# A transformer layer on one core: routed experts and the second shared half put into one block, a one-hot copy turned round, four DMA issues moved

## The chip, the cores and the metric

The kernel runs on one core of a Trainium2 chip. The metric is the device time of one execution in microseconds (us). The engines are TensorE (PE; its weight loads are shown as PEld), VectorE (DVE), ScalarE (ACT), GpSimd (POOL) and SyncE (SP); ACT, POOL and SP also issue DMAs. Each engine works through its own list of instructions in order and waits for others by semaphores.

## What is computed

The reference is one layer over 8 sequences of 1024 tokens with 256 features, in float32, with modulated norms. This is its core:

```
h = _layernorm(x) * (1 + ca) + sa
x = x + ga * linear_attention(h, W_qkv, W_out)
h = _layernorm(x) * (1 + cb) + sb
shared_out = (silu(h @ shared_gate_w) * (h @ shared_up_w)) @ shared_down_w
logits = h @ gate_w                        # 32 experts, width 512
xs = h * sigmoid(max(logits))              # each token goes to its best expert
routed_out = expert MLP of argmax(logits), applied to xs
x = x + gb * (shared_out + routed_out)
```

The 8192 tokens are 64 tiles of 128. Each token meets the shared MLP and one of 32 experts.

## The kernel before, in words

There are four blocks one after the other, `attention`, `shared_first`, `routed` and `shared_last` (called from `build`, lines 128 to 139). At the end of a block every engine waits for all others.

Products of full precision are made of three products of two parts each (`mm3`, line 87): a leading part (`_hi`), which ACT copies, and a remainder (`_lo`), which DVE or POOL subtracts.

`attention` leaves the rows after its norm in a DRAM tensor (`h2_rows`), except the last eight tiles, whose second norm is done in the next block.

`shared_first` (line 878) does the shared MLP for the first half of the tokens, 8 groups of 4 tiles, and beside it the routing for all. The order on each engine is written out by hand. SP loads the rows of group 0, the gate and up weights in four pieces, and the later rows. ACT (from line 1171) issues a load of two modulation rows and of the four down pieces of the shared weights, then does `norm2(0)` (two tiles of the last eight), the leading part of the first rows (`rows_lead(0)`, line 1175), of two gate/up pieces, `norm2(1)`, one down piece, a gate/up piece, then `split_by_expert(0)` (line 1149), another down piece, `norm2(2)`, the first silu and `h2T_copy(0)`. `split_by_expert` copies the one-hot rows of 56 tiles from tile order to expert order, so that DVE's scan (line 1360) can count each token's place within its expert; a second, small call does the last 8 tiles. POOL makes the remainders of the weights (`gu_rest`, line 1230, `dn_rest`, line 1234) and modulates the last eight tiles in pairs (`modulate`, lines 1240 and 1242). PE's order (from line 1088) is rows turned, gate/up product 0, first pair of the last eight tiles turned (`h2_transpose(0)`, line 1035), gate/up product 1, `logits(0)` (line 1043), `h2_transpose(1)`, down product 0, gate/up product 2, `logits(1)`, down product 1, and `turn(1)` (line 1002). Later POOL scatters the scaled rows of all tokens to slots in DRAM, sorted by expert (line 1277).

`routed` (line 1728) walks over slot tiles, 84 of them in this run, in rounds of four. ACT loads the rows and stores the results (lines 1919 and 1923), PE turns the rows (line 1861), multiplies by gate and up (`mm3`), turns the product (line 1887) and multiplies by down (line 1897); ACT copies the result to SBUF (line 1954). These steps run one tile apart. SP loads the weights of the experts one after the other and POOL splits them into two parts (lines 1842 and 1844). A last, short pass (`body(last_used + 1, False, True)`, line 1800) does the steps that are left of the last three tiles.

`shared_last` (line 1472) does the shared MLP for the second half, again 8 groups of 4 tiles, and adds up the output. SP loads rows (line 1547) and stores results; PE turns rows (line 1596) and does the products; ACT and DVE split the turned rows (lines 1654 and 1710); POOL gathers the routed results of four tiles of each half per group (lines 1577 and 1580) into one buffer for each half; DVE combines them (lines 1685 to 1704). In DVE's list the combination of the first half (`combine_early`, line 1685) stands directly ahead of the subtraction for the next group (line 1710).

Of the kernel before, what the change touches and what calls it, by code (L numbers as in the profile page):

```python
# [23 lines left out]
F32 = mybir.dt.float32  # L24
# [69 lines left out]
def build(nc, x_d, wqkv_d, wo_d, gate_d, sw_d, rw_d, c_d, wmod_d, out_d):  # L94
# [10 lines left out]
    with ExitStack() as whole:  # L105
# [30 lines left out]
        with ExitStack() as scope:  # L136
            routed(nc, scope, locals())
        with ExitStack() as scope:
            shared_last(nc, scope, locals())
# [738 lines left out]
def shared_first(nc, scope, g):  # L878
# [93 lines left out]
    with nc.Block() as block:  # L972
# [138 lines left out]
        def _(act):  # L1111
# [360 lines left out]
def shared_last(nc, scope, g):  # L1472

    X1, ident, slot_i = g["X1"], g["ident"], g["slot_i"]
    sw_hi, sw_lo, gb = g["sw_hi"], g["sw_lo"], g["gb"]
    h2_t, xs_d, ys_d, out_t = g["h2_t"], g["xs_d"], g["ys_d"], g["out_t"]
    spare = g["spare"]
# [4 lines left out]

    def sb(name, shape, dt=F32):
        return scope.enter_context(nc.sbuf_tensor(f"s_{name}", shape, dt))

    def sem(name):
        return spare.pop()

    def ps(name, shape):
        return scope.enter_context(nc.psum_tensor(f"s_{name}", shape, F32))

    rows = [sb(f"rows{n}", [P, G, E]) for n in range(2)]
    h_hi = [sb(f"h_hi{n}", [P, EC, G * P], F32R) for n in range(2)]
    h_lo = [sb(f"h_lo{n}", [P, EC, G * P], F32R) for n in range(2)]
    act_g = [sb(f"act_g{n}", [P, G * P]) for n in range(2)]
    prod = [sb(f"prod{n}", [P, G * P]) for n in range(2)]
    a_hi = [sb(f"a_hi{n}", [P, G * P], F32R) for n in range(2)]
    a_lo = [sb(f"a_lo{n}", [P, G * P], F32R) for n in range(2)]  # L1500
    gated = sb("gated", [P, G, E])
    pT = ps("pT", [P, EC, G * P])
    pG, pU = [ps(f"pG{n}", [P, 512]) for n in range(2)], [ps(f"pU{n}", [P, 512]) for n in range(2)]
    pY = ps("pY", [P, G, E])
    names = "turned hs_hi hs_lo gu_done silu_done mul_done ahi alo down_done y_out where_set"
    s = {n: sem(n) for n in names.split()}
    noted = g["noted"]
    rows_in = [sem(f"rows_in{n}") for n in range(2)]
    gu = lambda w, m, c, j: w[:, (m * EC + c) * I + j * P:(m * EC + c) * I + j * P + P]
    dn = lambda w, j: w[:, 2 * EC * I + j * E:2 * EC * I + (j + 1) * E]  # L1510

    got = [sb(f"got{n}", [P, G, E]) for n in range(2)]
    res = [sb(f"res{n}", [P, G, E]) for n in range(2)]
    where = [sb(f"where{n}", [P, 1], I32) for n in range(2 * G)]
    got_in, stored = [sem(f"got_in{n}") for n in range(2)], [sem(f"stored{n}") for n in range(2)]
    early_gated, early_done, y_gated, y_done = (sem(n) for n in ("early_gated", "early_done", "y_gated", "y_done"))

    def wait(eng, name, value):
        if not isinstance(value, int) or value > 0:
            eng.wait_ge(s[name], value)  # L1520

    def groups(b, n, per=1):

        return b * (2 * per) + (n + 1) * per

    def batches(eng, body):
        body(0, True, False)
        body(1, False, False)
        with eng.Fori(2, HB) as b:
            body(b, False, False)  # L1530
        body(HB, False, True)

    with nc.Block() as block:
        @block.sync
        def _(sp):
            def store(b, n):

                sp.wait_ge(early_done, groups(b, n))  # L1540
                sp.dma_start(out_t[:, bass.ds(b * TB + n * G, G), :], res[0][:, :, :]).then_inc(stored[0], 16)
                sp.wait_ge(y_done, groups(b, n))
                sp.dma_start(out_t[:, bass.ds((b + b0) * TB + n * G, G), :], res[1][:, :, :]).then_inc(stored[1], 16)

            def load(b, n):
                wait(sp, "turned", groups(b, n - 2))
                sp.dma_start(rows[n][:, :, :], h2_t[:, bass.ds((b + b0) * TB + n * G, G), :]).then_inc(rows_in[n], 16)

            def body(b, first=False, final=False):

                load(b, 1)
                if not first:
                    store(b - 1, 1)
                if not final:
                    load(b + 1, 0)
                store(b, 0)

            load(0, 0)
            body(0, first=True)
            with sp.Fori(1, HB - 1) as b:  # L1560
                body(b)
            body(HB - 1, final=True)
            store(HB - 1, 1)
            for n in range(2):
                sp.wait_ge(stored[n], 16 * NG)

        @block.gpsimd
        def _(pool):
            def group(b, n):

                for m, used in ((0, early_gated), (1, s["y_out"])):
                    if not isinstance(b, int) or b or n:
                        pool.wait_ge(used, groups(b, n - 1))
                        apart(pool, noted, b)
                    for t in range(G):
                        T = (b + m * HB) * TB + n * G + t
                        pool.tensor_copy(where[m * G + t][:, :], slot_i[:, bass.ds(T, 1)]).then_inc(s["where_set"], 1)  # L1577
                        pool.wait_ge(s["where_set"], groups(b, n - 1, 2 * G) + (m * G + t + 1))
                        apart(pool, noted, b)
                        pool.indirect_dma_start(out=got[m][:, t, :], out_offset=None, in_=ys_d,  # L1580
                                                in_offset=bass.IndirectOffsetOnAxis(ap=where[m * G + t][:, 0:1], axis=0)).then_inc(got_in[m], 16)

            for n in range(2):
                group(0, n)
            with pool.Fori(1, HB) as b:
                for n in range(2):
                    group(b, n)

        @block.tensor
        def _(pe):  # L1590
            def turn(b, n):
                pe.wait_ge(rows_in[n], b * 16 + 16)
                wait(pe, "hs_lo", groups(b, n - 1))
                for t in range(G):
                    for c in range(EC):
                        mm = pe.transpose(pT[:, c, t * P:t * P + P], rows[n][:, t, c * P:c * P + P], ident[:, :])  # L1596
                mm.then_inc(s["turned"], 1)

            def gate_up(b, n, j):
                k = j % 2  # L1600
                wait(pe, "hs_lo", groups(b, n))
                wait(pe, "mul_done", groups(b, n - 1, IC) + j - 1)
                for m, out in ((0, pG[k]), (1, pU[k])):
                    for c in range(EC):
                        mm = mm3(pe, out[:, :], (gu(sw_hi, m, c, j), gu(sw_lo, m, c, j)), (h_hi[n % 2][:, c, :], h_lo[n % 2][:, c, :]),
                                 c == 0, c == EC - 1)
                mm.then_inc(s["gu_done"], 1)

            def down(b, n, j):
                wait(pe, "alo", groups(b, n - 1, IC) + j + 1)  # L1610
                if j == 0:
                    wait(pe, "y_out", groups(b, n - 1))
                for t in range(G):
                    l = slice(t * P, t * P + P)
                    mm = mm3(pe, pY[:, t, :], (a_hi[j % 2][:, l], a_lo[j % 2][:, l]), (dn(sw_hi, j), dn(sw_lo, j)),
                             j == 0 and t % 2 == 0, j == IC - 1, skip_group_check=True)
                mm.then_inc(s["down_done"], 1)

            def body(b, first, last):
                for n in range(1 if last else 2):  # L1620
                    if not last:
                        turn(b, n)
                    if not first or n:
                        gate_up(b, n - 1, 3)
                        down(b, n - 1, 2)
                    if not last:
                        gate_up(b, n, 0)
# [393 lines left out]
```

## Time and profile before

| | us |
|---|---|
| median of 3 runs | 1474.88 |
| lowest and highest | 1471.99 and 1475.6 |
| the profiled execution | 1475.0 |
| its span, first to last instruction | 1473.4 |

PE is busy 1316.5 us of the span, 89%, with a mean granted clock of 0.961 of full speed; DVE, ACT and POOL are each busy about half the time. By the timeline, `shared_first` begins at 643.2 us, `routed` at 840.8 and `shared_last` at 1309.9. In a timeline row stand the start and the duration in us, the engine (or its DMA queue: ACTq, SPq), the line, the operation, what it writes and reads, and in brackets how long the engine was idle before it and what ended that.

### The profile page before, as it was taken

The page shows a single profiled execution, that of the slowest core. Times are in us where ns is not written, and L with a number is a line of the kernel's source. Part 1 is how long each engine was busy: PE and PEld are TensorE (multiplying, and loading weights), DVE is VectorE, ACT ScalarE, POOL GpSimd, SP SyncE. Part 2 cuts the span into 40 slices and gives each one's busy share as a digit, 9 for nine tenths or more (in the row PEclk, how much of TensorE's full clock was granted, in tenths as well). Part 3 has the DMA queues.
Part 4 walks back from the last instruction along what each step waited for, and adds up shares of the span by engine and source line. Part 5 has one row for each costly group of instructions (what it writes and reads, how often), then busy time and mean ns, then how long its engine had stood idle before and what let it go on. Part 6 is the DMA issues. An engine that isn't in the chain of part 4 may idle for free. (4 is left out here: it accounts for less than half of the span.)

```text
span 1473.4 us, 31692 instructions
## 1 busy us (share of the span) xinstructions
PE 1316.5 (89%) x10041; PEld 1111.7 (75%) x10044; DVE 709.3 (48%) x1504; ACT 723.8 (49%) x1290; POOL 719.6 (49%) x570
## 2 busy tenths in 40 slices
PE   4787888999999999968799799999999999969997
PEld 2676777878788888857677678888888877848886
DVE  3666767666666666646455522222222221216666
ACT  2565757777777776755345333333333333313332
POOL 1222534444445444534357476657564764224664
PEclk8898999999999999989999999999999999989998
DMA  6700020202020202052245455445444644233443
GB/s 211 240 2 1 16 80 16 79 14 78 14 78 17 75 21 71 21 133 68 88 134 170 145 208 170 163 152 185 145 160 140 210 143 150 82 96 101 143 143 114
DMA packets 97055, 157.69 MB, mean 107 GB/s; under 512 B 7512, under 2 KB 75096, under 8 KB 96864
## 3 DMA queue, kind: packets, MB, share of 16 engines
q1 hardware_dynamic: 61584, 98.91, 20.2%
q0 software_dynamic: 11008, 33.57, 7.1%
q10 hardware_dynamic: 24400, 24.39, 5.1%
q8 instruction: 38, 0.62, 0.2%
q14 instruction: 25, 0.20, 0.0%
HBM read 103.85 MB, written 52.99 MB: 106 GB/s over the span
## 5 line engine op out<-in xcount | busy, mean ns | idle before, releaser
L1842 POOL TENSOR_TENSOR w_hi<-raw,nought 128x1024 fp32r<-128x1024 f32 x62 | 117.4, 1894 | 153.5 <-DMA raw<-in_rw 143.1
L708 POOL TENSOR_SCALAR_AFFINE_SELECT A<-A 128x1536 f32<-128x1536 f32 x64 | 100.7, 1573 | 143.6 <-ACT A L642 143.5
L1982 DVE TENSOR_TENSOR r_prod<-r_U,r_act_g 128x512 f32<-128x512 f32 x84 | 58.1, 692 | 233.1 <-ACT r_act_g L1940 233.1
L1897 PE MATMUL r_D<-w_down,LG 128*128 x672 | 159.2, 380 | 1.7 <-ACT LG L1954 1.7
L1940 ACT ACTIVATE r_act_g<-r_G 128x512 f32<-128x512 f32 x84 | 50.2, 597 | 214.7 <-PE r_U L91 214.7
L1844 POOL TENSOR_TENSOR w_lo<-raw,w_hi 128x1024 fp32r<-128x1024 f32 x62 | 147.4, 2378 | 4.9
L1897 PEld LDWEIGHTS r_D<-w_down,LG 128*128 128x128 f32 x672 | 121.1, 190 | 15.3 <-issue 2.4
L688 POOL TENSOR_TENSOR qz<-qT,k_sums 128x512 f32<-128x512 f32 x33 | 42.1, 1275 | 133.0 <-DVE k_sums L769 133.0
L1277 POOL DMA_INDIRECT slot_rows<-f_sw_raw,slot_i x64 | 68.9, 1076 | 65.7 <-DVE slot_i L1390 32.8
L1976 DVE TENSOR_TENSOR x_lo<-r_X,x_hi 128x256 fp32r<-128x256 f32 x84 | 35.6, 424 | 124.0 <-ACT x_hi L1931 123.9
L642 ACT ACTIVATE A<-pS 128x1536 f32<-128x1536 f32 x64 | 92.2, 1441 | 0.0
L1580 POOL DMA_INDIRECT s_got<-slot_results,s_where x64 | 68.4, 1068 | 43.5 <-POOL s_where L1577 43.5
L89 PE MATMUL pQ<-h_hi,wq_lo 128*128 128x256 f32 x264 | 80.4, 305 | 4.6 <-DVE h_lo L745 2.5
L89 PE MATMUL pO<-wo_hi,o_lo 128*128 128x256 f32 x128 | 41.6, 325 | 46.8 <-issue 39.3
L89 PE MATMUL r_G<-w_hi,x_lo 128*128 x168 | 75.1, 447 | 8.4 <-issue 4.1
L449 PE MATMUL pS<-q_even_odd,kT 32*128 32x256 f32 x1024 | 73.3, 400 | 6.5 <-DVE kT L751 4.1
L1954 ACT ACTIVATE LG<-r_D 128x256 f32<-128x256 f32 x84 | 32.4, 385 | 92.4 <-PE r_D L1897 92.4
L90 PE MATMUL pQ<-h_lo,wq_hi 128*128 128x256 f32 x264 | 77.0, 292 | 0.0
L91 PE MATMUL pQ<-h_hi,wq_hi 128*128 128x256 f32 x264 | 77.0, 292 | 0.0
L497 PE MATMUL pN<-A,v_pad 128*32 128x128 f32 x2048 | 73.0, 286 | 0.0
L89 PEld LDWEIGHTS pO<-wo_hi,o_lo 128*128 128x128 f32 x128 | 24.3, 190 | 59.1 <-issue 58.9
L91 PE MATMUL r_G<-w_hi,x_hi 128*128 x168 | 67.3, 400 | 0.0
(277 smaller groups left out, 3929.1 us busy)
## 6 DMA issues: line engine op xcount, KB each, us to landing
raw<-in_rw SPq DMA_DIRECT2D x64, 512.0 KB, 5.5
w_down<-in_rw SPq DMA_DIRECT2D x32, 512.0 KB, 3.8
slot_rows<-X SPq DMA_DIRECT2D x24, 512.0 KB, 5.9
r_rows<-slot_rows ACTq DMA_DIRECT2D x44, 256.0 KB, 2.9
slot_results<-LG ACTq DMA_DIRECT2D x42, 256.0 KB, 2.9
X<-in_x SPq DMA_DIRECT2D x8, 1024.0 KB, 12.2
f_sw_raw<-h_rows POOLq DMA_DIRECT2D x16, 512.0 KB, 4.4
out<-s_res SPq DMA_DIRECT2D x16, 512.0 KB, 3.1
```

Source lines behind the costliest of these rows:

```text
L89: pe.matmul(out, lhs[1], rhs[0], start=start, stop=False, **kw)
L90: pe.matmul(out, lhs[0], rhs[1], start=False, stop=False, **kw)
L91: return pe.matmul(out, lhs[0], rhs[0], start=False, stop=stop, **kw)
L449: mm = pe.matmul(pS4[:, j, c * 2 * P:(c + 1) * 2 * P].rearrange("p (h l) -> p h l", h=2), kT[p % 2][r, c, l], q_even_odd[p % 2][r, c, :, l ...
L497: mm = pe.matmul(pN[32 * j:32 * j + 32, 0, c, :], v32, A[i % 2][:, j, c * 2 + eo, :], start=i % TB == 0 and c == 0 and eo == 0, stop=True, ...
L642: act.activation(A[i % 2][:, 1:4, :, :].rearrange("p n h l -> p n (h l)"), pS4[:, 1:4, :], ACT.Copy).then_inc(s["sc_copied"], 1)
L708: pool.affine_select(out=a, in_=a, compare_op=ALU.is_ge, fill=0.0, base=0, pattern=[[0, 12], [1, P]], channel_multiplier=-1).then_inc(s["s ...
L1277: pool.indirect_dma_start(out=xs_d, out_offset=bass.IndirectOffsetOnAxis(ap=slot_i[:, k * G + t:k * G + t + 1], axis=0), in_=to_scale[k % ...
L1580: pool.indirect_dma_start(out=got[m][:, t, :], out_offset=None, in_=ys_d, in_offset=bass.IndirectOffsetOnAxis(ap=where[m * G + t][:, 0:1], ...
L1842: pool.tensor_tensor(w_hi[:, slot, w], raw[k][:, w], nought[:, :].broadcast_to([P, W3]), ALU.add).then_inc(w_lead, 1)
L1844: pool.tensor_tensor(w_lo[:, slot, w], raw[k][:, w], w_hi[:, slot, w], ALU.subtract).then_inc(w_ready, 1)
L1897: mm = pe.matmul(pD[:, 0:E], aT[k % 2][:, j, :], w_down[:, bass.ds(slot, 1), j * E:(j + 1) * E].rearrange("p a w -> p (a w)"), start=j == ...
```

## The change

The functions `routed` and `shared_last` become one function, `experts`, with one block. The buffers of the late half lie over those of the routed half that are free by then (rows and gathered rows over the raw weights, the split rows over the weight remainders, results over the down weights), and its PSUM tiles over the routed ones. The steps of the late half keep their code with the prefix `late_`. The first group's start is put into the last pass of the routed loop, on PE and on ACT; SP and POOL go on with the late loads and gathers when their routed work is done, behind one wait each. DVE goes on with the late half after the routed loop. In `shared_first`, the four down pieces are issued behind `norm2(0)`, and the one-hot copy writes in order and reads with a stride.

```diff
             def split_by_expert(n):
                 lo, hi = ((0, T7), (T7, NT))[n]
                 wait(act, "marked", (1, PB + 1)[n])
-                act.activation(by_expert[n][:, :].rearrange("p (x t) -> p t x", x=X), onehot[:, lo:hi, :], ACT.Copy).then_inc(s["split_out"], 1)
+                act.activation(by_expert[n][:, :].rearrange("p (x t) -> p x t", x=X), onehot[:, lo:hi, :].rearrange("p t x -> p x t"),
+                               ACT.Copy).then_inc(s["split_out"], 1)
...
+            norm2(0)
             for j in range(IC):
                 act.dma_start(dn(sw_raw, j), dn(sw_d, j)).then_inc(dn_in[j], 16)
-            norm2(0)
             rows_lead(0)
...
+    late_rows, got = [over(raw[0], n, E) for n in range(2)], [over(raw[1], n, E) for n in range(2)]
+    res, gated = [over(w_down, n, E) for n in range(2)], over(w_down, 2, E)
+    h_hi, h_lo = [over(w_lo, n, G * P) for n in range(2)], [over(w_lo, 2 + n, G * P) for n in range(2)]
+    a_hi, a_lo = ([over(w_lo, 4 + m, 512)[:, n, :] for n in range(2)] for m in range(2))
...
         @block.sync
-            experts(sp, load)
+            each_expert(sp, load)
+            sp.wait_ge(w_ready, 2 * X)
+            late_load(0, 0)
+            late_body(0, first=True)
...
         @block.gpsimd
+            each_expert(pool, split, 1)
+            last_used = pool.value_load(rounds_i[0:1, 0:1], min_val=SURE - 1, max_val=STEPS - 1)
+            for h in range(U // 2):
+                pool.wait_ge(y_stored[h], last_used * 16 + 16)
+                apart(pool, noted, last_used)
+            for n in range(2):
+                group(0, n)
...
         @block.tensor
             def body(it, first, last):
...
                     if not behind(3):
                         down(it, k - 3)
+                    if last and k == 0:
+                        late_turn(0, 0)
+                    if last and k == 1:
+                        late_gate_up(0, 0, 0)
+                if last:
+                    late_gate_up(0, 0, 1)
+                    wait(pe, "y_out", it * U)
             rounds(pe, body)
+            batches(pe, late_body)
...
         @block.scalar
             def body(it, first, last):
...
+                    if last and k == 0:
+                        lead_rows(0, 0)
+                    if last and k == 1:
+                        silu(0, 0, 0)
+                        lead(0, 0, 0)
...
             last_used = rounds(act, body)
             store(last_used, U // 2 - 1)
+            batches(act, late_body)
```

## Rows read from the trace of the kernel before

**Rows 1.** Two windows: busy time by engine, granted clock, DMA share, GB/s

```profile
core 0: us, PE busy (x) PEld busy (x) DVE busy (x) ACT busy (x) POOL busy (x), PEclk, DMA share, GB/s
649.00:651.00 2.00, 0.51 (x3) 0.51 (x4) 0.00 (x0) 0.00 (x0) 0.00 (x0) 0.50 1.13 332
668.00:673.00 5.00, 4.64 (x22) 4.64 (x23) 2.40 (x4) 4.02 (x9) 2.91 (x4) 0.51 0.00 0
```

**Rows 2.** Timeline, the start of the first shared half

```profile
643.62 3.29 ACTq L1173 DMA_DIRECT2D f_sw_raw<-in_sw  x4
...
646.95 1.09 ACT L1116 ACTIVATE f_h<-X,f_shift,f_rstd 128x256 f32<-128x256 f32 x2 [6.74 <-DVE f_shift L1415]
...
650.49 1.97 PE L1002 MATMUL f_pT<-ident,f_rows 128*128 128x128 f32 x8 [8.73 <-DMA f_rows<-h_rows]
...
655.54 0.76 PE L89 MATMUL f_pG<-f_h_hi,sw_lo 128*128 128x512 f32 x1 [3.08 <-POOL sw_lo L1230]
```

**Rows 3.** Timeline, from the one-hot copy to the second turn of rows

```profile
656.27 8.46 ACT L1149 ACTIVATE f_by_expert<-onehot 128x1792 bf16<-128x1792 bf16 x1
...
660.31 0.74 POOL L1234 TENSOR_TENSOR sw_lo<-f_sw_raw,sw_hi 128x256 fp32r<-128x256 f32 x1
...
663.62 1.27 POOL L1242 TENSOR_TENSOR f_h<-f_h,f_sc 128x512 f32<-128x512 f32 x1
...
664.76 3.90 DVE L1360 TENSOR_TENSOR_SCAN f_upto<-f_by_expert 128x1792 bf16<-128x1792 bf16 x1 [9.90 <-ACT f_by_expert L1149]
...
665.97 3.20 POOL L1234 TENSOR_TENSOR sw_lo<-f_sw_raw,sw_hi 128x256 fp32r<-128x256 f32 x1
...
668.36 1.92 PE L1043 MATMUL f_pT<-gate,f_h2T 128*128 128x32 f32 x8 [4.92 <-ACT f_h2T L1144]
...
670.09 1.09 PE L1035 MATMUL f_pT<-ident,f_h 128*128 128x128 f32 x4
...
678.33 1.03 PE L1002 MATMUL f_pT<-ident,f_rows 128*128 128x128 f32 x8
```

**Rows 4.** ACT's plain copy (by line: busy, mean ns) and PE's strided read (timeline)

```profile
L642 ACT ACTIVATE A<-pS 128x1536 f32<-128x1536 f32 x64 | 92.2, 1441 | 0.0
...
711.14 1.09 PE L1062 MATMUL f_pT<-f_upto,f_ones 128*128 128x512 bf16 x1
712.04 0.40 PE L1063 MATMUL f_pT<-f_first_base,f_ones 128*128 128x512 bf16 x1
```

**Rows 5.** Timeline, the passage to the second shared half, and the gathers' landing

```profile
1300.45 0.60 PE L1887 MATMUL r_A<-ident,r_prod 128*128 128x128 f32 x4
...
1301.87 1.99 PE L1897 MATMUL r_D<-w_down,LG 128*128 x8 [0.81 <-ACT LG L1954]
...
1306.80 0.38 ACT L1954 ACTIVATE LG<-r_D 128x256 f32<-128x256 f32 x1 [2.44 <-PE r_D L1897]
...
1309.89 0.18 POOL L1577 COPY s_where<-slot_i 128x1 int32<-128x1 int32 x1 [47.14 <-POOLq L1805]
...
1315.07 0.96 POOL L1580 DMA_INDIRECT s_got<-slot_results,s_where  x1 [0.27 <-POOL s_where L1577]
...
1318.14 0.79 PE L89 MATMUL s_pG<-s_h_hi,sw_lo 128*128 128x512 f32 x1 [2.37 <-DVE s_h_lo L1710]
...
1322.50 0.39 PE L89 MATMUL s_pG<-s_h_hi,sw_lo 128*128 128x512 f32 x1
...
1325.46 0.39 PE L89 MATMUL s_pY<-sw_hi,s_a_lo 128*128 128x256 f32 x1
...
1332.58 1.22 DVE L1685 TENSOR_TENSOR s_res<-s_got,gb 128x1024 f32<-128x1024 f32 x1
...
DMA to landing us min/median/max: 2.7/2.9/4.7
```

**Rows 6.** Timeline, POOL's gathers in the loop and DVE's next combination

```profile
1350.52 1.22 DVE L1685 TENSOR_TENSOR s_res<-s_got,gb 128x1024 f32<-128x1024 f32 x1
...
1353.87 0.97 POOL L1580 DMA_INDIRECT s_got<-slot_results,s_where  x1 [0.83 <-POOL s_where L1577]
...
1355.86 1.11 POOL L1580 DMA_INDIRECT s_got<-slot_results,s_where  x1 [0.82 <-POOL s_where L1577]
```

More of the change, by code:

```diff
@@ L136, in build @@
         with ExitStack() as scope:
-            routed(nc, scope, locals())
-        with ExitStack() as scope:
-            shared_last(nc, scope, locals())
+            experts(nc, scope, locals())
 def attention(nc, scope, g):
@@ L1469, in _, with experts @@
                     tile_slots()
[L1472 to L1479, printed above, removed]
+def experts(nc, scope, g):
+    ident, expert_i, third_i, start_i, rounds_i = (g[n] for n in ("ident", "expert_i", "third_i", "start_i", "rounds_i"))
+    xs_t, ys_t, rw_d = g["xs_t"], g["ys_t"], g["rw_d"]
+    X1, slot_i, sw_hi, sw_lo, gb = (g[n] for n in ("X1", "slot_i", "sw_hi", "sw_lo", "gb"))
+    h2_t, ys_d, out_t = g["h2_t"], g["ys_d"], g["out_t"]
     G = 4
@@ L1483, in shared_last @@
     b0 = HB
[L1485 to L1531, printed above, removed]
@@ L1770, in wait, with late_wait, groups, batches @@
             eng.wait_ge(s[name], value)
-    def experts(eng, step, start=0):
+    def late_wait(eng, name, value):
+        if not isinstance(value, int) or value > 0:
+            eng.wait_ge(late[name], value)
+    def groups(b, n, per=1):
+        return b * (2 * per) + (n + 1) * per
+    def batches(eng, body):
+        body(0, True, False)
+        body(1, False, False)
+        with eng.Fori(2, HB) as b:
+            body(b, False, False)
+        body(HB, False, True)
+    def each_expert(eng, step, start=0):
         for e in range(start, SLOTS):
@@ L1852, in _ @@
             pool.wait_ge(w_ready, 2)
-            experts(pool, split, 1)
+            each_expert(pool, split, 1)
[3 more added lines that the diff above has]
+                apart(pool, noted, last_used)
+            for n in range(2):
+                group(0, n)
+            with pool.Fori(1, HB) as b:
+                for n in range(2):
+                    group(b, n)
         @block.tensor
@@ new lines, in late_body @@
+            def late_body(b, first, last):
+                for n in range(1 if last else 2):
+                    if not last:
+                        late_wait(dve, "hs_hi", groups(b, n))
+                        dve.tensor_tensor(h_lo[n][:, :, :], pT[:, :, :], h_hi[n][:, :, :], ALU.subtract).then_inc(late["hs_lo"], 1)
+                    if not first or n:
+                        chunk(b, n - 1, 3)
+                    if not last:
+                        chunk(b, n, 0)
+                    behind = (b if n else b - 1, 1 - n)
+                    if not first or n:
+                        sum_routed(*behind)
+                    if not last:
+                        chunk(b, n, 1)
+                    if not first or n:
+                        combine(*behind)
+                    if not last:
+                        chunk(b, n, 2)
+                        combine_early(b, n)
```

323 lines of the change are left out of this document (149 added, 174 removed).

## The prediction

> **What bounds the kernel now.** I read the windows first, then the timeline at the two places that the diff touches: the start of the first shared half and the passage from the routed experts to the second shared half. TensorE (PE) is the engine to follow: where nothing starves it, it runs without a gap, so a change pays only where PE stands still or runs at the lower clock. The windows show both at the first place [rows 1]: at 649 to 651 us the DMA share is 1.13 and PE is busy a quarter of the time, and at 668 to 673 us the granted clock is 0.51, the 1.2 GHz level. The timeline says why. PE waits 8.73 us for the first rows, and starts its first product at 655.54, held by POOL's weight remainder [rows 2]. It then waits 4.92 us for ScalarE's (ACT's) copy of the transposed rows [rows 3]; ACT is late because the one-hot copy held it for 8.46 us. At the second place PE does 25.0 us of clock time (1300.45 to 1325.46) with few products in it: two tails of routed tiles, a block end, a load of rows, transposes and a start at the lower clock [rows 5].
>
> **Part 1, the down pieces behind the first norm.** Four DMA issues of 3.29 us on ACT's queue move behind norm2(0) [rows 2]. Norm2(0) itself comes about 0.9 us earlier, and that buys nothing: POOL takes its rows only after two weight remainders. What counts is the DMA. The pieces are 512 KB that compete from 644 us on with the 512 KB of rows that PE waits for; at 332 GB/s [rows 1] they are 1.6 us of transfer. Half to all of this can come off the landing of the rows; I take 0.9 us, ends 0 and 1.6. The pieces are issued by 650.4 (norm2(0) from 646.0, 1.09 us, and 3.29), ahead of the rows' leading copy on ACT, so no ACT work is delayed, and SP's and POOL's queues are not passed. The first of them is wanted about 654.9, over 7 us after its new issue; if it is late, the one-hot copy slips by as much.
>
> **Part 2, the one-hot copy.** Now it reads in order and writes 2-byte elements 112 bytes apart: 8.46 us for 1792, 4.7 ns each. After the change it writes in order and reads 64 bytes apart. No row shows a strided read on ACT. Lower end: ACT's plain copy of 1536 elements is 1441 ns [rows 4], 0.94 ns each, so 1.7 us. Upper end: the present 8.46 us. Between them lies PE, which reads the scanned array at a step of 112 bytes: 512 columns from 711.14 to 712.04, 0.90 us or 1.76 ns each, while the in-order read behind it is 0.40 us in all [rows 4]. I take 1.8 ns, so 3.3 us: a read with a stride is nearest to that row.
>
> The Trainium skill, page "SBUF — State Buffer", section "Door 1: The DMA port swizzle", says that an access that crosses into a new 16-byte line pays a penalty. By that rule alone the new read pays at each element just as the old write did. If the two penalties are alike, the copy stays at 8.46 us; this is rival C below.
>
> With 3.3 us the copy would run from 655.4 (656.27 less 0.9) to 658.7. The scan behind it on VectorE (DVE), 3.90 us [rows 3], then runs 658.7 to 662.6. Here the gain meets a new wait. POOL's remainder of 0.74 us took 3.20 us when it began inside the scan, and ended 0.5 us after it [rows 3]: POOL stood still until DVE was done. So far that hit a remainder nobody was waiting for. Moved forward, the scan falls on POOL's remainder of 660.31 (now 659.4), which would end near 663.1 in place of 661.05. From there to the end of POOL's modulation at 664.89 is 3.84 us [rows 3], so PE gets its second pair of rows at 667.0. PE's transposes of them, at 670.09 before, start then: 3.0 us gained, where the copy alone would have given about 7 (rival B). ACT's copy is out at 662.3 (668.36 less 0.9 and 5.2) and PE's earlier products at 662.5 (663.44, where the 4.92 us began, less 0.9); with 1 us of logits PE then stands some 3.4 us ahead of the transposes, so I let the clock fall as it did before; the stretch at 1.2 GHz is used a little worse, 0.5 us off. **2.5 us net**, and from 670 to 678.33 PE had no gap, so this carries through; the rest of the stage hangs on PE's order and moves with it. For copies of 1.7 to 6 us it stays 2 to 3 us, as POOL is late either way. The second one-hot copy, 256 elements, falls on ACT with PE busy: nothing.
>
> The same page's section "Who interferes with whom" calls the port pair of DVE and POOL an exclusive lock, which a DVE operation with two SBUF inputs takes against a POOL operation that reads SBUF. The 3.20 us row agrees, and by this rule too the forecast of this part is 2.5 us; a reader who counts ACT alone would say 7.
>
> **Part 3, one block.** Gone: the block end between ACT's last copy at 1306.80 and POOL's first copy at 1309.89, and the order that it forced. SP's new wait is for the last expert's weights. POOL finished them 47.14 us before 1309.89 [rows 5], so the rows come before they are needed; behind this wait stand only later loads and stores. PE's order from 1300.45 on becomes: eight transposes, the last tile's transposes, a down, a gate/up, a down, a gate/up, then the first late down. By rows: 1.03 us (as at 678.33 [rows 3]), 0.60, 1.99, 2.96 (1322.50 to 1325.46, a gate/up and its wait at full clock), 1.99 and 2.96 [rows 5], 11.5 us, less some 0.5 us of overlap between neighbours: 11.0. The 2.37 us that PE waited for the split of the turned rows before 1318.14 lie beside a transpose set and a down (2.6 us). PE stays at work, so the start at the lower clock (1318.14 to 1322.50 for what takes 2.96) goes as well. The first late down comes at 1311.5 in place of 1325.46: **14.0 us**.
>
> Part comes back. The last ACT copy of routed results now stands behind a gate/up on PE and a silu and a lead on ACT; it comes 2.1 us later (1308.9), and so do its store and POOL's first copy (1312.0). Queued behind POOL's new wait are all gathers. The fourth started 5.2 us after the first copy (1315.07) and lands 2.9 us later [rows 5]: 1320.1. DVE wants it at 1332.58 less 14.0, 1318.6, and directly behind it in DVE's order stands the subtraction that PE needs: 1.5 us of PE time. The next four gathers land by 1326, some 2 us before their use. **12.5 us net.** Ends: 14.0 if the gathers land at once; 9.1 if they land after 4.7 us (the longest, 1.8 more) and the wait drops the clock (1.6: 4.36 less about 2.75).
>
> **Sum.** The profiled execution took 1475.0 us (span 1473.4 and 1.6 around it); the median of the runs is 1474.88, the same. 1475.0 − 2.5 − 12.5 = **1460.0**. Other stages change nothing: the tile loop and the late loop hold the same instructions.
>
> **Rivals.** A measurement of this kernel can tell 0.3%, 4.4 us.
> - B, POOL slips in front of the scan, or its other work is not held: part 2 gives 7.0 us, 1455.5. For it: ACT's chain alone allows it. Against: the 3.20 us row. 15%.
> - C, the strided read costs what the write cost: only the 0.9 us of part 1 stays, 1461.6. For it: a step of 64 bytes is as far from plain order as 112. Against: PE's strided read. 15%.
> - D, the routed drain is held more: a slow last store and slow gathers make part 3 worth 9.1 or less, 1463.4 to 1466. 8%.
> - E, slower than before: POOL's pace sets the late section. In its loop a gather starts every 1.99 us (1353.87 to 1355.86) and eight are needed per group of 17.94 us (1332.58 to 1350.52) [rows 6]. From 2.24 us on POOL decides; at 2.65 the six looped groups cost 3.3 us each, 19.6 in all: 1479.6. For it: POOL loses time when DVE reads two arrays. Against: the loop is the same code and has 2 us to spare. 3%.
> - F, the overlap does not come about (the late rows or the waits hold PE until the routed results are out): part 1 and 2 alone, 1472.5. Against: every release lies ahead of its use in the rows. 4%.
>
> **How the numbers follow.** The forecast has 55%, with its own range 1457 to 1463. The range must drop no more than 2 in 10: B, C and D are taken in, E and F are not: 1454 to 1466. Faster by over 0.3% are the forecast, B, C and D, 0.93; F lies within 0.3%, 0.04; E is slower, 0.03.
>
> **What would show it.** Part 1: the first transposes near 649.6. Part 2: the one-hot copy at 3.3 us, a POOL remainder of some 3 us inside the scan around 660, the second pair's transposes near 667, and PE idle ahead of them. Part 3: late transposes right behind a routed down, no lower clock at the passage, the first late down about 11 us behind them, ACT's last routed copy some 2 us later than before relative to PE, and DVE waiting 1 to 2 us for the first gathers. Wrong would be a copy above 6 us, a POOL that is not held, or a PE that waits for the late rows.

## The result and the profile after

| | us |
|---|---|
| before, median of 6 runs beside it | 1475.19 |
| after, median of 6 runs (lowest and highest) | 1462.86 (1459.85 and 1467.92) |
| ratio, 95% interval | 0.9923 (0.9903 to 0.9943) |
| the profiled execution of after | 1464.11 |
| its span | 1462.5 |

The change took 12.3 us off, 0.8%; the forecast was 15.0 us, a time of 1460.0 with a range from 1454 to 1466.

The first place is the start of the first shared half. This is the timeline of the changed kernel, from the moved DMA issues to the second turn of rows, in the columns of [rows 2, 3]. Lines of after carry numbers two or so lower: line 1000 is the turn of rows, 1033 the turn of the last eight tiles, 1147 the one-hot copy, 1233 a POOL remainder, 1241 the end of a modulation.

```profile
645.31 0.86 ACTq L1173 DMA_DIRECT2D f_sw_raw<-in_sw  x2
...
646.20 1.14 ACTq L1173 DMA_DIRECT2D f_sw_raw<-in_sw  x2
649.39 1.97 PE L1000 MATMUL f_pT<-ident,f_rows 128*128 128x128 f32 x8 [8.32 <-DMA f_rows<-h_rows]
...
655.16 3.34 ACT L1147 ACTIVATE f_by_expert<-onehot 128x1792 bf16<-128x1792 bf16 x1
...
658.53 3.90 DVE L1359 TENSOR_TENSOR_SCAN f_upto<-f_by_expert 128x1792 bf16<-128x1792 bf16 x1 [4.78 <-ACT f_by_expert L1147]
...
659.21 3.73 POOL L1233 TENSOR_TENSOR sw_lo<-f_sw_raw,sw_hi 128x256 fp32r<-128x256 f32 x1
662.25 1.07 PE L1041 MATMUL f_pT<-gate,f_h2T 128*128 128x32 f32 x8
...
665.93 1.27 POOL L1241 TENSOR_TENSOR f_h<-f_h,f_sc 128x512 f32<-128x512 f32 x1
667.25 1.11 PE L1033 MATMUL f_pT<-ident,f_h 128*128 128x128 f32 x4 [3.92 <-POOL f_h L1241]
...
676.39 1.03 PE L1000 MATMUL f_pT<-ident,f_rows 128*128 128x128 f32 x8
```

The copy fell from 8.46 us [rows 3] to 3.34. The scan starts 6.2 us earlier by the clock and takes POOL's remainder into it, which lasts 3.73 us in place of 0.74. PE now waits 3.92 us for POOL, not 4.92 us for ACT. So the links of the forecast are all there, and still the second turn of rows comes only 1.94 us earlier than in [rows 3]; 0.7 us of it, as of every clock time here, is there because the stage itself began that much sooner in this execution.

Next comes the third turn of rows, in the same view, with the first product that places the tokens (line 1060), POOL's first scatter and the start of the routed experts (line 1676):

```profile
696.65 0.19 PE L1048 MATMUL f_pT<-f_count,f_ones 128*128 128x32 bf16 x1
699.51 1.94 PE L1000 MATMUL f_pT<-ident,f_rows 128*128 128x128 f32 x8 [2.67 <-DVE f_tiles_i L1371]
...
710.51 1.09 PE L1060 MATMUL f_pT<-f_upto,f_ones 128*128 128x512 bf16 x1
...
720.47 1.05 POOL L1276 DMA_INDIRECT slot_rows<-f_sw_raw,slot_i  x1 [34.44 <-DVE slot_i L1389]
...
723.58 1.06 PE L1000 MATMUL f_pT<-ident,f_rows 128*128 128x128 f32 x8 [2.07 <-DVE f_own L1386]
...
840.95 0.10 POOL L1676 MEMSET nought<- 128x1 f32 x1 [6.83 <-POOLq L970]
```

And three windows of after, with the columns of [rows 1]:

```profile
699.50:703.00 3.50, 3.49 (x13) 3.16 (x14) 0.65 (x3) 1.49 (x2) 0.00 (x0) 0.55 0.05 17
...
699.51:710.51 11.00, 11.00 (x58) 9.69 (x59) 4.31 (x11) 4.25 (x6) 0.00 (x0) 0.86 0.14 48
...
667.00:672.00 5.00, 4.75 (x20) 4.48 (x21) 2.79 (x4) 1.12 (x2) 4.67 (x6) 0.50 0.15 52
```

Behind a wait of 2.67 us eight transposes take 1.94 us, and the granted clock of the 3.5 us from there is 0.55, near the 1.2 GHz level; the stretch from 667 us is at that level too (0.50). In before the third turn of rows ran at full clock, and the fall came at the fourth. These are its two turns, the product behind the fourth, and the window from the third turn to the placing product (line 1062 there, at 711.14 [rows 4]):

```profile
701.63 1.06 PE L1002 MATMUL f_pT<-ident,f_rows 128*128 128x128 f32 x8 [2.86 <-DVE f_tiles_i L1372]
...
724.21 1.94 PE L1002 MATMUL f_pT<-ident,f_rows 128*128 128x128 f32 x8 [2.07 <-DVE f_own L1387]
...
736.35 0.80 PE L89 MATMUL f_pG<-f_h_hi,sw_lo 128*128 128x512 f32 x1 [5.35 <-DVE f_h_lo L1329]
```

```profile
701.63:711.14 9.51, 9.44 (x57) 8.34 (x58) 4.31 (x11) 4.25 (x6) 0.00 (x0) 1.00 0.17 55
```

From the third turn to the placing product PE takes 11.00 us where it took 9.51, with hardly a gap in either, at a granted clock of 0.86 against 1.00; DVE and ACT are busy for the same time in both. That is 1.49 us, as much as the third turn was ahead (1.43 us, counted from the start of the stage). The routed experts start at 840.95; by the timeline of before it was 840.8. Nothing of the first half's gain is left.

The second place is the passage to the second shared half: the tail of the routed tiles on PE (lines 1724 and 1734), the late transposes (1743), ACT's last routed copy (1846), POOL's gathers (1670 and 1673), DVE's combination (1928) and subtraction (1953).

```profile
1300.13 1.89 PE L1734 MATMUL r_AD_s_Y<-w_down,LG 128*128 x8
1301.86 1.04 PE L1743 MATMUL r_X_s_T<-ident,raw 128*128 128x128 f32 x8
1302.73 0.60 PE L1724 MATMUL r_AD_s_Y<-ident,r_prod 128*128 128x128 f32 x4
...
1308.12 1.89 PE L1734 MATMUL r_AD_s_Y<-w_down,LG 128*128 x8
...
1310.22 0.37 ACT L1846 ACTIVATE LG<-r_AD_s_Y 128x256 f32<-128x256 f32 x1
...
1312.61 0.28 PE L89 MATMUL r_AD_s_Y<-sw_hi,w_lo 128*128 128x256 f32 x1
...
1313.06 0.18 POOL L1670 COPY where<-slot_i 128x1 int32<-128x1 int32 x1 [49.06 <-DMA slot_results<-LG]
...
1318.72 0.96 POOL L1673 DMA_INDIRECT raw<-slot_results,where  x1 [0.27 <-POOL where L1670]
...
1321.53 1.22 DVE L1928 TENSOR_TENSOR w_down<-raw,gb 128x1024 f32<-128x1024 f32 x1 [1.83 <-DMA raw<-slot_results,where]
...
1323.93 1.22 DVE L1953 TENSOR_TENSOR w_lo<-r_X_s_T,w_lo 128x1024 fp32r<-128x1024 f32 x1
...
1325.20 0.50 PE L89 MATMUL r_G<-w_lo,sw_lo 128*128 128x512 f32 x1 [1.75 <-DVE w_lo L1953]
```

From the late transposes to the first late down is 10.75 us (1301.86 to 1312.61), where [rows 5] show 25.0 us. The price stands in the last three rows: DVE waits 1.83 us for the first gathers with the subtraction queued behind it, and PE waits 1.75 us for that.

### The profile page after: what moved, and what is told of

Its sections match the earlier page's. It is cut to its first block and busy times, and to the rows that moved or that the text cites. A ratio compares the mean times of both kernels' runs of the same rounds, so it can differ in the third digit from the quotient of the medians.

```text
span 1462.5 us, 31689 instructions
## 1 busy us (share of the span) xinstructions
PE 1313.3 (90%) x10043; PEld 1108.1 (76%) x10044; DVE 713.1 (49%) x1504; ACT 718.2 (49%) x1290; POOL 722.2 (49%) x570
## 5 line engine op out<-in xcount | busy, mean ns | idle before, releaser
L1734 PE MATMUL r_AD_s_Y<-w_down,LG 128*128 x672 | 159.0, 379 | 0.0
L1734 PEld LDWEIGHTS r_AD_s_Y<-w_down,LG 128*128 128x128 f32 x672 | 121.2, 190 | 13.1
L1902 DVE TENSOR_TENSOR x_lo<-r_X_s_T,x_hi 128x256 fp32r<-128x256 f32 x84 | 35.6, 425 | 124.1 <-ACT x_hi L1823 124.0
L1673 POOL DMA_INDIRECT raw<-slot_results,where x64 | 70.0, 1094 | 43.5 <-POOL where L1670 43.5
L1846 ACT ACTIVATE LG<-r_AD_s_Y 128x256 f32<-128x256 f32 x84 | 32.3, 385 | 89.3 <-PE r_AD_s_Y L1734 89.3
L89 PE MATMUL r_U<-w_hi,x_lo 128*128 x168 | 67.4, 401 | 0.0
```

The source lines that it names most:

```text
L89: pe.matmul(out, lhs[1], rhs[0], start=start, stop=False, **kw)
L1734: mm = pe.matmul(pD[:, 0:E], aT[k % 2][:, j, :], w_down[:, bass.ds(slot, 1), j * E:(j + 1) * E].rearrange("p a w -> p (a w)"), start=j == ...
```

## The experiments

One ruler serves for all: times in us behind the issue of the modulation rows, the first thing ACT does in the first shared half. It removes what the stages ahead of it do to the clock time. The first table is worked out from the timelines, one profiled execution for each row. The kernels in it are those of the experiments below, and "new copy" says whether the one-hot copy reads with a stride. A turn is PE's eight transposes of a group's rows, the second pair is PE's transposes of the second pair of the last eight tiles, the first scatter is POOL's, and the routed start is POOL's first instruction in the routed experts. The diffs are against the changed kernel, those of stage_alone and copy_alone against before.

| kernel | new copy | first turn | second pair | second turn | third turn, its length | first scatter | routed start |
|---|---|---|---|---|---|---|---|
| before | no | 7.30 | 26.90 | 35.14 | 58.44, 1.06 | 77.91 | 197.64 |
| block_alone | no | 7.03 | 26.63 | 34.93 | 58.23, 1.06 | 77.71 | 199.26 |
| copy_alone | yes | 7.15 | 25.01 | 34.18 | 57.29, 1.94 | 78.27 | 197.99 |
| stage_alone | yes | 6.91 | 24.77 | 33.98 | 57.09, 1.94 | 78.09 | 197.70 |
| after | yes | 6.89 | 24.75 | 33.89 | 57.01, 1.94 | 77.97 | 198.45 |
| after_again | yes | 6.76 | 24.60 | 33.92 | 57.03, 1.94 | 78.11 | 197.51 |
| fill_turn | yes | 6.70 | 24.54 | 33.68 | 56.79, 1.07 | 74.80 | 194.04 |
| block_fill_turn | no | 7.17 | 26.75 | 34.97 | 58.28, 1.06 | 76.31 | 194.89 |
| combine_behind | yes | 6.95 | 24.81 | 34.09 | 57.20, 1.94 | 78.25 | 198.40 |
| fill_combine | yes | 6.94 | 24.77 | 34.01 | 57.12, 1.07 | 75.13 | 195.35 |
| scale_early | yes | 6.81 | 24.66 | 33.93 | 57.03, 1.94 | 78.09 | 197.04 |
| pool_order | yes | 6.59 | 22.08 | 33.05 | 56.17, 1.38 | 77.23 | 196.99 |

Not every column repeats equally well. Before and block_alone do the same work up to the routed start, and there they are 1.6 us apart; at the third turn and at the first scatter they are 0.2 apart.

The second table cuts the rest of the span at the first late down.

| kernels | routed start to first late down | first late down to the end |
|---|---|---|
| without the one block (before, copy_alone, stage_alone) | 484.1 to 484.6 | 147.3 to 147.9 |
| with it, combination in its old place (7 profiles) | 468.3 to 471.7 | 149.5 to 150.8 |
| with it, combination moved (4 profiles) | 467.8 to 472.1 | 147.1 to 147.8 |

**block_alone: the one block without the other two parts.**

```diff
-                act.activation(by_expert[n][:, :].rearrange("p (x t) -> p x t", x=X), onehot[:, lo:hi, :].rearrange("p t x -> p x t"),
-                               ACT.Copy).then_inc(s["split_out"], 1)
+                act.activation(by_expert[n][:, :].rearrange("p (x t) -> p t x", x=X), onehot[:, lo:hi, :], ACT.Copy).then_inc(s["split_out"], 1)
...
-            norm2(0)
             for j in range(IC):
                 act.dma_start(dn(sw_raw, j), dn(sw_d, j)).then_inc(dn_in[j], 16)
+            norm2(0)
```

> The one block alone, on the old one-hot copy and the old order of the down pieces. Theory R (ring): the end of the first shared half is set by POOL's row scatters and the copies that scale their rows, so parts 1 and 2 give nothing behind it, and this kernel takes what the whole change takes, 1462.9 us within 0.7. Rival P (PE): the 2.5 us of parts 1 and 2 do reach the end and something else took them from the profiled run; then this kernel takes 1465.4. In both, the passage to the second half takes PE about 10.8 us from the late transposes to the first late down.

Measured: 1463.55 us (1462.0 to 1464.91), ratio 0.9922 [0.9908, 0.9937], the same as the whole change. Its timeline at the third turn of rows:

```profile
701.72 1.06 PE L1000 MATMUL f_pT<-ident,f_rows 128*128 128x128 f32 x8 [2.86 <-DVE f_tiles_i L1370]
...
721.20 1.05 POOL L1275 DMA_INDIRECT slot_rows<-f_sw_raw,slot_i  x1 [32.89 <-DVE slot_i L1388]
...
724.30 1.94 PE L1000 MATMUL f_pT<-ident,f_rows 128*128 128x128 f32 x8 [2.06 <-DVE f_own L1385]
```

With the old copy the third turn runs at full clock behind a longer wait, and the lower clock comes one turn later, behind 2.06 us.

**stage_alone: parts 1 and 2 without the block**, and **copy_alone: part 2 without part 1**, both in the kernel before. The diffs are the first two hunks of the change, and the first of them.

> Parts 1 and 2 alone, in the kernel before with its four blocks. Theory R: the second turn of rows comes about 1.5 us earlier relative to the start of the first shared half, the first scatter some 0.6 us earlier, the routed experts within 0.5 us of where they were; the time is that of before, 1475.2 within 0.7. Rival P: 1472.7, and the routed experts start about 2.5 us earlier relative to the start of the first shared half.

> Part 2 alone, in the kernel before. The copy takes 3.3 us, and a POOL remainder of 3 us or more falls into the scan behind it, in every theory. Theory R: 1475.2 within 0.7, no change. Rival P: 1473.3, 1.9 us faster. If the order of the down pieces matters by itself, this kernel differs from the one with parts 1 and 2 by up to 0.9 us.

Measured: 1474.33 us (1473.06 to 1478.98), ratio 0.9999 [0.9988, 1.0009], and 1475.21 us (1472.96 to 1478.67), ratio 1.0002 [0.9992, 1.0011]. Neither is faster than before: the intervals leave at most 1.8 and 1.2 us, so the forecast's 2.5 us for the two parts is outside. In the first table part 1 brings the first rows about 0.3 us earlier: 7.03 to 7.30 in the four kernels without it, 6.59 to 6.95 in the eight profiles with it. Parts 1 and 2 together have 1.2 us at the second turn of rows and 1.35 at the third; behind the third turn the first scatter is no earlier than before. So the gain goes between those two columns. My expectation put the first scatter 0.6 us earlier, and its time rested on Theory R, that the scatters set the end. The time came as R said, but not for its reason, as the next two experiments show.

**scale_early: the scaling copies one place earlier, from the fourth on.**

```diff
-            scale_at = [(2, 0), (2, 1), (2, 2), (3, 0), (3, 2), (4, 3), (4, 0), (4, 2), (5, 3), (5, 0), (5, 2),
-                        (6, 3), (6, 0), (6, 2), (7, 3), (7, 1)]
+            scale_at = [(2, 0), (2, 1), (2, 2), (3, 3), (3, 0), (3, 2), (4, 3), (4, 0), (4, 2), (5, 3), (5, 0), (5, 2),
+                        (6, 3), (6, 0), (6, 2), (7, 3)]
```

> The changed kernel, with every scaling copy on ACT from the fourth on one place earlier in ACT's order, so that POOL has three scatter groups in the fourth group of PE where it had two, and one in the last. Theory R: POOL's scatters set the second part of the stage; the last scatter comes about 5 us earlier relative to the first, PE waits less for ACT's copies, and the routed experts start 3 to 5 us earlier: 1458 to 1460. Rival: PE's own order sets the stage; the scatters end earlier and the end of the stage stays: 1462.9 within 0.7. Slower, 1464 or more, if ACT now stands in front of loads that have not landed and PE behind ACT.

Measured: 1462.64 us (1460.81 to 1464.71), ratio 0.9914 [0.9895, 0.9932]. This is POOL at the end of the stage, the last scatter and the first instruction of the next block:

```profile
825.28 0.97 POOL L1276 DMA_INDIRECT slot_rows<-f_sw_raw,slot_i  x1 [0.30 <-issue]
841.24 0.10 POOL L1676 MEMSET nought<- 128x1 f32 x1 [14.99 <-POOLq L970]
```

The last scatter starts 181.1 us behind the modulation rows; in after it is 190.65. The scatters end 9.6 us sooner and POOL stands idle for 15 us, yet the routed experts start at 197.04 (197.5 to 198.45 in the two profiles of after). Theory R falls: the ring of scatters does not set the end of this stage.

**fill_turn: gate/up product 3 of the second group ahead of the third turn of rows**, so that PE works through the wait for the token counts; and **block_fill_turn**, the same on block_alone.

```diff
             for k in range(NG + 1):
+                if k == 2:
+                    gate_up(k - 1, 3)
                 if k < NG:
                     turn(k)
                 if k:
-                    gate_up(k - 1, 3)
+                    if k != 2:
+                        gate_up(k - 1, 3)
                     down(k - 1, 2)
```

> The changed kernel, with gate/up product 3 of the second group put ahead of the third turn of rows on PE, so that PE works through the wait for the token counts (2.67 us). Theory C (clock): what parts 1 and 2 gained was lost in the third turn of rows, which ran at the 1.2 GHz level behind that wait (1.94 us for eight transposes where 1.06 were taken before). With the wait filled the transposes take about 1.05 us, the first scatter comes 2.5 to 4 us earlier relative to the start of the half (before: 77.9 us behind the issue of the modulation rows), and the routed experts start as much earlier: 1459 to 1460.5 us. Rival R (ring): the scatters set the end whatever PE does; the first scatter comes earlier, the routed experts do not, 1462.9 within 0.7.

> The same move of gate/up product 3, on the kernel with the one block alone (old one-hot copy, old order of the down pieces). Theory C: there was no lower clock to mend here, so only the wait of 2.86 us goes; the first scatter comes about 1.2 us later than in the kernel with the move and the whole change, and so do the routed experts: 1460.5 to 1461.5. Rival R: as the kernel with the whole change, 1462.9 to 1463.6, and no difference between the two that reaches the routed experts.

Measured: fill_turn 1458.03 us (1456.46 to 1461.75), ratio 0.9892 [0.9869, 0.9915]; block_fill_turn 1464.11 us (1457.76 to 1464.75), ratio 0.9921 [0.9903, 0.994]. The timeline of fill_turn:

```profile
699.30 1.07 PE L1000 MATMUL f_pT<-ident,f_rows 128*128 128x128 f32 x8
...
717.31 1.05 POOL L1279 DMA_INDIRECT slot_rows<-f_sw_raw,slot_i  x1 [31.46 <-DVE slot_i L1392]
...
720.41 1.06 PE L1000 MATMUL f_pT<-ident,f_rows 128*128 128x128 f32 x8 [2.07 <-DVE f_own L1389]
...
836.55 0.10 POOL L1679 MEMSET nought<- 128x1 f32 x1 [6.82 <-POOLq L970]
```

No wait, no lower clock. The move brings the first scatter 3.2 us forward where the copy is new (77.97 to 74.80) and 1.4 us where it is old (77.71 to 76.31), though the wait that it fills was the longer one there. Now the two kernels differ by 1.5 us at the first scatter: the gain of parts 1 and 2, which was missing in that column. That is what Theory C said of this place. The times do not show as much. At the routed start the two differ by 0.85 us, less than the spread between kernels that share the stage (194.04 here, 195.35 in fill_combine), and the intervals of the two ratios overlap. For block_fill_turn the profile flatters: the profiled execution is the fastest of five (1457.76), the others took 1461.17 to 1464.75, and the median is no better than that of block_alone (1463.55), where the expectation had 1460.5 to 1461.5. So on the old copy the move is worth nothing that the times show, and on the new one 4.5 us (1458.03 against 1462.55 in after_again).

**pool_order: the second modulation ahead of the two remainders.**

```diff
             modulate(0)
+            modulate(1)
             dn_rest(0)
             gu_rest(2)
-            modulate(1)
```

> The changed kernel, with POOL's modulation of the second pair put ahead of the two weight remainders that stood before it, so that the remainder held by the scan no longer delays it. Forecast by rows: the modulation itself falls into the scan and ends about 664.2 where it ended at 667.2 (on the clock of the changed kernel's profile), the second pair is turned 2.9 us earlier, PE stands about 1 us ahead of it in place of 3.9. If the low clock there comes from this wait, it goes too. If the third turn of rows falls to the low clock again and the ring follows, the time stays at 1462.9 within 0.7; if the gain carries, 1459 to 1460.5. Rival: down product 0 and gate/up product 2 now wait for the remainders that stand behind: no gain at the second turn of rows.

Measured: 1463.49 us (1461.18 to 1466.62), ratio 0.9929 [0.991, 0.9948]. POOL's modulation and PE's next two waits:

```profile
659.60 4.27 POOL L1239 TENSOR_TENSOR f_h<-f_h,f_sc 128x512 f32<-128x512 f32 x1
...
665.27 0.65 PE L1033 MATMUL f_pT<-ident,f_h 128*128 128x128 f32 x4 [1.51 <-POOL f_h L1241]
667.17 0.55 PE L89 MATMUL f_pY<-sw_hi,f_a_lo 128*128 128x256 f32 x1 [1.25 <-POOL sw_lo L1233]
```

This is why rival B did not come: the POOL operation that meets the scan is held, and here that is the modulation, for 4.27 us where the same operation on the first pair took 1.28. The second pair is turned 2.7 us earlier than in after. At the second turn of rows 0.84 us are left, the rest having gone to the 1.25 us wait for the remainder that now stands behind and to a longer stretch at the lower clock (from the second pair to the second turn the granted clock is 0.69 over 10.97 us, in after 0.74 over 9.14); at the first scatter 0.74; in the time, nothing that can be measured.

**combine_behind: the first late combination moved behind the second late subtraction.**

```diff
                     if not last:
                         late_wait(dve, "hs_hi", groups(b, n))
                         dve.tensor_tensor(h_lo[n][:, :, :], pT[:, :, :], h_hi[n][:, :, :], ALU.subtract).then_inc(late["hs_lo"], 1)
+                    if first and n:
+                        combine_early(0, 0)
...
                         chunk(b, n, 2)
-                        combine_early(b, n)
+                        if not first or n:
+                            combine_early(b, n)
```

> The changed kernel with DVE's first late combination (the first gathered rows) moved behind the subtraction for the second late group. Theory: the 1.75 us that PE waited for that subtraction, because DVE stood waiting for the fourth gather, go: 1461.1 us, and PE shows no wait for DVE's second late subtraction. Rival: the wait comes back at the next steps (the silu product behind the combination, or the next gathers, which wait for the first combination): 1462.9, no change. Slower, 1464 or more, if the next gathers come so late that DVE waits for them in the loop.

Measured: 1459.93 us (1458.52 to 1461.13), ratio 0.9896 [0.9878, 0.9914]. Its DVE rows, and PE's turns of the second and third late group:

```profile
1317.98 1.03 PE L1743 MATMUL r_X_s_T<-ident,raw 128*128 128x128 f32 x8
...
1320.12 1.22 DVE L1953 TENSOR_TENSOR w_lo<-r_X_s_T,w_lo 128x1024 fp32r<-128x1024 f32 x1 [0.65 <-ACT w_lo L1865]
1321.31 1.23 DVE L1928 TENSOR_TENSOR w_down<-raw,gb 128x1024 f32<-128x1024 f32 x1
...
1335.98 1.03 PE L1743 MATMUL r_X_s_T<-ident,raw 128*128 128x128 f32 x8
```

The subtraction starts 3.8 us earlier in clock time and the gathered rows are there when DVE comes to them. The two turns of rows are 18.00 us apart; in after they start at 1318.22 and 1338.03, 19.81 apart. From the first late down to the end takes 147.1 us, in after 149.9. The wait is gone, and nothing took its place. So the wait cost 1.8 us between these two turns and 2.8 us to the end, more than the 1.5 us of the forecast; by the times it is 2.6 us (1459.93 against 1462.55 in after_again). Where the last 1 us of it arises no run shows.

**after_again: the changed kernel once more.**

> The changed kernel once more, to see what of its profile repeats: 1462.9 us within 1.0. In every theory that stands, the third turn of rows runs at the 1.2 GHz level again (1.94 us), the routed experts start 197.5 to 198.7 us behind the issue of the modulation rows, from the late transposes to the first late down PE takes 10.7 to 10.9 us, PE waits 1.7 to 1.8 us for the second late subtraction, and from the first late down to the end of the span it is 149.5 to 150.1 us.

Measured: 1462.55 us (1461.07 to 1463.85), ratio 0.9911 [0.9895, 0.9926]. Third turn 1.94 us, PE's wait for the second late subtraction 1.76 us, 149.9 us to the end. The part between does not repeat so well: routed start to first late down 471.66 us in the first profile, 469.38 here, of the same instructions.

**fill_combine, fill_both_combine and fill_both_combine_scale: the moves together.** The first joins fill_turn and combine_behind. The second makes fill_turn's move at the fourth turn of rows too (`k in (2, 3)` for `k == 2`); the third adds scale_early's list.

> The changed kernel with both mends: gate/up product 3 of the second group ahead of the third turn of rows, and the first late combination behind the second late subtraction. If the two gains are independent, as their profiles say, 4.4 us (routed experts at 194.0 behind the modulation rows) and 2.8 us (147.1 from the first late down to the end) come off: 1455.7. Rival: a gain is given back to the clock elsewhere, 1458 to 1460.

> As the kernel with both mends, with the same move at the fourth turn of rows as well, where PE waits 2.07 us for DVE's pick. If the wait is PE's only loss there, 2.0 us more: 1453.7. Rival: PE then waits 6.4 us for the subtraction of the turned rows, which hangs on DVE and not on PE; the product moved ahead lengthens that wait by its own time, and nothing comes off: 1455.7 within 0.7.

> As the one before, with the scaling copies one place earlier as well. By its profile alone that move was worth 1.4 us of the first half's stage: 1.4 us less than the kernel without it. Rival: those 1.4 us were lost to the waits of ACT for loads here, no difference.

Measured: 1457.26 us (1455.21 to 1459.79), ratio 0.9874 [0.9858, 0.989]; 1458.33 us (1457.38 to 1462.61), 0.9886 [0.987, 0.9902]; 1455.47 us (1453.95 to 1457.92), 0.9872 [0.9855, 0.9888]. Fill_combine is 5.3 us below after_again on the same chip, where its expectation had 7.2. The move at the fourth turn buys nothing, as its rival said: the routed experts start at 196.01 on the ruler, in fill_combine at 195.35. This is the product behind that turn, first in after, then in fill_both_combine:

```profile
735.23 0.80 PE L89 MATMUL f_pG<-f_h_hi,sw_lo 128*128 128x512 f32 x1 [6.39 <-DVE f_h_lo L1328]
```

```profile
735.71 0.79 PE L89 MATMUL f_pG<-f_h_hi,sw_lo 128*128 128x512 f32 x1 [9.34 <-DVE f_h_lo L1331]
```

The wait grew by 2.95 us, about the length of the product that was moved ahead. The third kernel is the fastest measured, 7.1 us below after_again. The intervals of the three overlap, so what the earlier scaling adds stays open.

## Why the prediction was right, and where it was wrong

**Part 3, the one block: right in mechanism, and nearly in size.** The passage went from 25.0 to 10.75 us (forecast 11.0), ACT's last routed copy came 2.0 us later relative to PE (forecast 2.1), DVE waited 1.83 us and PE 1.75 (forecast 1.5). Over the two tables the block is worth 12.4 to 16.3 us up to the first late down (forecast 14.0) and gives back 1.6 to 3.5 behind it. Alone it took the time from 1474.99 to 1463.55, 11.4 us, where the forecast said 12.5. The term that was too small is the price of the wait: 2.8 us to the end, not 1.5. That this wait is the price, and the only one that shows, is what combine_behind says: without it the rest of the span is 147.1 us, as without the one block (147.3 to 147.9).

**Part 2, the copy: its first links right.** 3.34 us (forecast 3.3) and 1.86 ns an element: PE's strided read [rows 4] was the right neighbour, and rival C, with a penalty as large for the read as for the write, fell. The Trainium skill, page "SBUF — State Buffer", section "Door 1: The DMA port swizzle", has each access that crosses to a new 16-byte line pay a penalty. The trace agrees that both strided copies take longer for an element than ACT's plain copy of f32 (0.94 ns [rows 4]), but the write took 2.5 times as long as the read. POOL's remainder was held for 3.73 us, as forecast. The second pair of rows was turned at 667.25, and that this is so near the forecast 667.0 is luck: the forecast went by the clock of before, and this stage began 0.7 us sooner. On the ruler it is 24.75 against 23.81, 0.9 us late: the copy began 0.42 us earlier and not 0.9, and POOL's modulation was held a little too (1.72 us for its first operation, 1.29 in block_alone). At the second pair 2.15 us were gained, where the forecast had 3.0. Rival B's price of 7 us is more than its rows give: 664.89 less 0.9 puts the second pair at 664.0, 6.1 us ahead of 670.09.

**The step that failed: "2.5 us net, and from 670 to 678.33 PE had no gap, so this carries through; the rest of the stage hangs on PE's order and moves with it."** It failed twice.
- In size. Part 1 brought the first rows about 0.3 us earlier, not 0.9. From the second pair to the second turn of rows PE took 9.14 us in place of 8.24, at a granted clock of 0.74 in place of 0.83: 0.9 us more, where I allowed 0.5. At the second turn 1.25 us were gained, not 2.5.
- In what lies behind. It did not carry through. In all six profiles with the new copy and the old orders of PE and POOL, the third turn of rows runs at the 1.2 GHz level behind a 2.67 us wait; in before and block_alone it runs at full clock behind 2.86 us. That cost what had been gained: 1.49 us from this turn to the placing product, against a lead of 1.43. Before and block_alone have their fall at the fourth turn (1.94 us behind 2.06 or 2.07), and there it costs little, as PE stands behind that turn waiting for DVE anyway: the wait shrinks from 6.39 us in after to 5.35 in before, and the product behind it starts 12.14 us after the turn in before, 11.65 in after. So the changed order moved the fall from a place where a wait hid most of it to one where nothing does. I read PE's gaps only up to 678.33 and took the later ones as fixed, while [rows 1] had shown a stretch at the lower clock close behind PE's waits.

Without this term the sum is 1475.0 − 12.5 = 1462.5, and 1462.86 was measured. That the time lies in the range, and just within the forecast's own 1457 to 1463, is part 3's doing; for the rest it is luck, as the ends were set for other errors than this one. By the time alone rival C (1461.6) and rival D (1463.4) fit better than the forecast; against C speaks the copy of 3.34 us, against D that the combination began 2.8 us behind the issue of the fourth gather (1318.72 to 1321.53), not 4.7, and that part 3 gave 11.4 us, not 9.1. I gave rival B 15%, but a gain smaller than 2.5 us in part 2 had a case only where the copy itself was slow.

What stays open is why a wait of 2.67 us lost the clock in one order of events and a wait of 2.86 us did not in the other; in pool_order the same 2.67 us left the eight transposes at 1.38 us, between the two. The runs show that filling the wait at the third turn removes the fall there, and that the gain then reaches the first scatter. Filling it takes the wait away as well; on the old copy, where only a wait was there to fill, the first scatter comes 1.4 us forward, on the new one 3.2.

## What to carry to other kernels

A gain early in a stage must be followed through every later wait of the bounding engine: here a lead of 1.4 us went along with a fall of the clock one turn sooner, and was gone. A loss counts by where it falls: ahead of a long wait for another engine it is mostly hidden. Where two blocks follow each other, the passage is worth counting in the bounding engine's time, and what is queued directly behind the first wait for new data should be work that nobody waits for. Work that is ready can be put ahead of a wait, but only where the next instruction isn't held by another engine anyway.

## What was not expected of the hardware

- ACT reads 2-byte elements 64 bytes apart at 1.86 ns each (3339 ns for 1792) and writes them 112 bytes apart at 4.7 ns [rows 3]; its plain copy of f32 takes 0.94 ns each [rows 4].
- The same four DMA issues on ACT's queue took 2.0 us (0.86 and 1.14) when they began 2.8 us behind the issue of the modulation rows, and 3.29 us when they began 0.4 us behind it [rows 2]. In both kernels SP was issuing loads beside them.
- From the start of the routed experts to the first late down, the same instructions took between 467.8 and 472.1 us in eleven profiled executions. So a difference of 1 us in the first half can be read from that stage, but not from the whole time.
